# GpSimd instead of VectorE makes the low part of ten steps in a kernel of mixed dense and sparse experts

### What is the reference?

```python
def _L0_ffn_ref(hidden_states, gate_weight, gate_up_proj, down_proj):
    x = hidden_states.reshape(-1, H)                      # H = 256
    probs = softmax(x @ gate_weight.T)                    # 32 experts
    top_vals, top_idx = jax.lax.top_k(probs, TOP_K)       # 8, then cut at a cumulated 0.8
    combine = ...                                         # weight of each expert for each token
    def body(acc, params):
        w_gu, w_d, ce = params
        g, u = jnp.split(x @ w_gu.T, 2, axis=-1)          # 96 + 96 columns
        h = jax.nn.silu(g) * u
        return (acc + h @ w_d.T * ce[:, None], None)
    out, _ = jax.lax.scan(body, jnp.zeros_like(x), (gate_up_proj, down_proj, combine.T))

x = x + 0.5 * _L0_ffn_ref(_layernorm(x), ...)
x = x + _L0_attn_ref(_layernorm(x), ...)
x = x + 0.5 * _L0_ffn_ref(_layernorm(x), ...)
```

### What does the change do?

In steps 1 to 10 of the second dense block, in both passes, `h_lo` is made by GpSimd (the function `low` of its program, which exists in the kernel before but is never called there) and not by VectorE. The waits of TensorE and of VectorE on these ten results go to GpSimd's semaphore. Nothing else changes.

```diff
         def low_on_pool(i, f):
-            return False
+            return i == 1 and 1 <= f <= 10
```

### What does the profiler show before the change?

One profiled execution on the slowest core, in us unless ns is written; L12 is line 12 of the kernel. 1 busy time (PEld: TensorE's weight loads), 2 busy tenths in 40 slices (PEclk: granted clock), 3 DMA queues, 4 the chain that ended last, 5 costly groups with the idle time before them and its releaser, 6 DMA issues. The chain is left out here.

```text
span 2320.4 us, 45077 instructions
## 1 busy us (share of the span) xinstructions
PE 2016.9 (87%) x15568; PEld 1338.4 (58%) x15568; DVE 1632.7 (70%) x3673; ACT 1182.5 (51%) x2232; POOL 796.8 (34%) x645
## 2 busy tenths in 40 slices
PE   6989998889996883898989889844899999889998
PEld 3646665556564552676777777634565665555655
DVE  6786676667874773788888888733568676666885
ACT  3543235553322772788888888721342334564322
POOL 3436740007642441223322233211231763003661
PEclk9999999999998995999999999967899999999999
DMA  4551118971211447111111110033020113995120
GB/s 173 203 175 58 57 41 192 214 191 47 62 34 51 163 154 254 35 47 48 41 41 43 52 41 24 13 132 114 19 64 27 39 50 90 211 213 129 53 65 25
DMA packets 249554, 213.82 MB, mean 92 GB/s; under 512 B 154252, under 2 KB 213204, under 8 KB 249392
## 3 DMA queue, kind: packets, MB, share of 16 engines
q1 hardware_dynamic: 226352, 173.82, 26.9%
q0 software_dynamic: 18432, 21.07, 3.2%
q10 hardware_dynamic: 4608, 16.78, 1.8%
HBM read 93.99 MB, written 113.34 MB: 89 GB/s over the span
## 5 line engine op out<-in xcount | busy, mean ns | idle before, releaser
L825 PE MATMUL ffn_gu<-ffn_x_hi,w_cut 128*128 128x512 bf16 x1920 | 614.8, 382 | 5.5 <-ACT ffn_sg L647 3.1
L647 ACT ACTIVATE ffn_sg<-ffn_gu 128x512 f32<-128x512 f32 x240 | 143.0, 596 | 538.8 <-PE ffn_gu L825 538.7
L1849 ACT ACTIVATE scan_arena<-scan_ps 128x512 bf16<-128x512 f32 (+4 forms) x640 | 329.4, 579 | 78.1 <-PE scan_ps L1920 50.6
L825 PE MATMUL ffn_gu<-ffn_x_lo,w_cut 128*128 128x512 bf16 x960 | 366.8, 382 | 0.0
L563 POOL DMA_INDIRECT ffn_arena<-ys,ffn_r_idx x192 | 206.4, 1075 | 457.4 <-DMA ys<-ffn_slot_temps 366.5
L863 PE MATMUL ffn_out<-w_cut,ffn_h_hi 128*128 128x256 bf16 x1920 | 327.7, 273 | 18.9 <-DVE ffn_h_lo L1164 18.3
L1149 DVE TENSOR_TENSOR ffn_su<-ffn_sg,ffn_gu 128x512 f32<-128x512 f32 x240 | 164.5, 686 | 216.0 <-PE ffn_gu L825 207.7
L825 PEld LDWEIGHTS ffn_gu<-ffn_x_hi,w_cut 128*128 128x128 bf16 x1920 | 190.4, 99 | 211.8 <-issue 11.0
L863 PE MATMUL ffn_out<-w_cut,ffn_h_lo 128*128 128x256 bf16 x960 | 261.8, 273 | 0.0
L1920 PE MATMUL scan_ps<-scan_arena 128*128 128x128 bf16 x2688 | 238.7, 220 | 13.6 <-ACT scan_arena L1849 9.5
L555 POOL DMA_INDIRECT xs<-ffn_arena,ffn_r_idx x192 | 197.8, 1030 | 128.4 <-issue 85.3
(11 more groups left out here) (255 smaller groups left out, 3830.3 us busy)
## 6 DMA issues: line engine op xcount, KB each, us to landing
ys<-ffn_slot_temps SPq DMA_DIRECT2D x128, 256.0 KB, 3.2
xs<-ffn_arena ACTq DMA_DIRECT2D x32, 512.0 KB, 2.8
cols<-qkv_cols SPq DMA_DIRECT2D x8, 1536.0 KB, 5.3
ffn_slot_temps<-ffn_w_dram SPq DMA_DIRECT2D x12, 768.0 KB, 5.1
rows<-qkv_rows SPq DMA_DIRECT2D x8, 1036.0 KB, 8.4
scan_rows<-rows SPq DMA_DIRECT2D x32, 259.0 KB, 2.9
scan_cols<-cols SPq DMA_DIRECT2D x32, 256.0 KB, 2.7
ffn_slot_temps<-down_s_dram SPq DMA_DIRECT2D x16, 384.0 KB, 3.5
```

The costliest lines, as they stand in the source:

```text
L647: nc.scalar.activation(sg[:, f % 2, :], g_ps[f % 2][:, :], ACT.Silu)\
L825: ins = nc.tensor.matmul(out[:, :], w(v, f, a, kk), xp[:, b.j, kk, :], start=(kk == 0 and n == 0), stop=(kk == KK - 1 and n == 2))
L1849: return nc.scalar.activation(out, in_, ACT.Copy, scale=scale)
```

### How long did it take before?

| | before |
|---|---|
| time, median of 3 runs (us) | 2322.97 (2321.29 to 2322.97) |
| profiled execution's own time (us) | 2322.16 |
| its span in the profile (us) | 2320.4 |
| mean granted TensorE clock, share of full speed | 0.962 |
| TensorE matmul busy, share of span | 2016.9 us, 87% |
| VectorE busy | 1632.7 us, 70% |
| ScalarE busy | 1182.5 us, 51% |
| GpSimd busy | 796.8 us, 34% |
| `h_lo` on VectorE (L1164) | 240 times, mean 744 ns |
| TensorE idle until an `h_lo` (L863) | 18.3 us in total, 17 times |

### What was predicted before the run?

TensorE was taken to set the pace, except where VectorE's routing makes the low part late. The sum was 2323.0 - 3.2 + 10.6 = 2330.4 us; the prediction was 2330.5 us, range 2325 to 2336.

### What happened to the run time?

Run time stayed within half a per cent, up by 0.49%.

| | before | after |
|---|---|---|
| time, median of 5 runs each (us) | 2322.97 (2321.29 to 2324.49) | 2333.51 (2331.92 to 2337.51) |
| ratio to before | | 1.0049, 95% interval 1.0037 to 1.0060 |
| profiled execution's own time (us) | 2322.16 | 2337.51 |
| its span (us) | 2320.4 | 2335.6 |

The change made the kernel slower by 10.5 us between the medians (0.45%); the ratio is estimated as 1.0049, and its interval stands for 8.6 to 13.9 us. The profiled execution after is the slowest of its five, so the two profiles differ by more (15.2 us of span) than the medians do. Of that, 2.55 us are there when the second dense block of the first pass begins, ahead of the first instruction that the change moves: one and the same matmul (L850) starts at 148.96 us before and at 151.51 after.

What follows compares the result with a forecast made beforehand.

Steps and rivals of the forecast that it cites:

- two waits of TensorE on the low part: Second dense block, one wait in each pass, 2.35 and 0.86 us: both should go, minus 3.2 us in all.
- stop twice for 5.3 us at the transposes: Third block's transposes, each pass: TensorE waits for normalized rows behind low part, scatter issues and root; 10.6 us in all.
- the scatter would end little later: End of the scatter: little later, because GpSimd waits for the third block's successor anyway; no size given.
- the routing on VectorE might be held up a little: Moved steps of the second dense block: VectorE's routing may be delayed while GpSimd works; no size given.
- a microsecond or two: TensorE after the new idle time: its clock may fall, adding this much; left out of the sum.
- The forecast of + 7.4 us: Whole kernel: removed waits, minus 3.2 us, and two new stops, plus 10.6 us, taking 2323.0 to 2330.4 us.

### Why was the prediction right in its cause and short in one term?

The main cause of the outcome: GpSimd executed its instructions in the order of its program, and the square root for the third block's norm stands there behind the first eight issues of the scatter. With the low part (`h_lo`) of step 10 ahead of the scatter, these issues begin 1.4 us after the high part (`h_hi`) of step 10 is made and no longer when the indices are ready, the root comes late, VectorE's normalization waits for it (6.6 us), and TensorE stops at the transposes of the third block for 4.68 us in the first pass and 4.57 us in the second. With the root alone moved ahead of the scatter, and all else as in the change, the kernel took 2318.64 us; with the late start alone, and all low parts on VectorE, it took 2335.95 us, against 2322.21 before in both cases. The first shows that the order is needed for the loss, the second that it is enough.

- The prediction said that two waits of TensorE on the low part, 2.35 and 0.86 us, would go, minus 3.2 us. This was right: both are gone in the trace after, and the kernel that keeps the change but has the root moved gained 3.6 us. The gain was larger than the waits: with steps 1 to 4 alone on GpSimd it was 5.3 us, and in its profile the steps 0 to 6 were 5.0 us shorter over both passes, since the clock no longer fell after the longer wait either (granted clock 1.00 for 0.67 in the 5 us behind it). The prediction had put no clock on this side of its sum.
- It said that TensorE would stop twice for 5.3 us at the transposes. The stops were 4.68 and 4.57 us, 9.25 in all for 10.6. Two durations were smaller. The eight issues up to the root took 1819.77 - 1809.70 = 10.07 us for 10.58. The low part took 1.16 us on GpSimd, where 1.53 had been read from one subtraction of the same shape; in the trace of the kernel before, the median of all 20 of these was 1.17 us (minimum, median and maximum in ns):

```profile
L527 POOL TENSOR_TENSOR ffn_x_lo<-ffn_xT,ffn_x_hi x20: 1146/1169/1606, 14.7 to 2174.6; 128x512 bf16<-128x512 f32 x20
```

- It said that the scatter would end little later. It ends no later than the rest: its last issue in the first pass starts at 333.46 us before and at 341.23 after, plus 7.77 us, and the matmul of step 15 behind the stop (L850) moved from 213.15 to 220.92, by the same 7.77. Two short waits of the sparse stages for scattered rows (L893), 0.9 and 0.5 us, are in the profile after and not in the one before, so the late scatter may have had a small price. It is not seen in the total: where the second dense block of the second pass begins, the shift is 7.46 us (L850, 1756.06 and 1763.52).
- It said that the routing on VectorE might be held up a little while GpSimd works. It was: beside one of the moved low parts a product took 1.10 us for 0.26 (rows in the section on the hardware). No wait of TensorE in the two blocks came of it.
- The step that was short: "a microsecond or two" for TensorE's clock, which was not put into the sum. After each stop the clock fell, and the following step took 6.99 and 6.81 us for 4.34: 5.1 us in all. With the measured terms the sum is - 5.0 + 9.25 + 5.1 = 9.4 us, or 10.8 us with the 3.6 us that the kernel with the root moved gained in place of the 5.0; the measured 10.5 lies between. Without the clock on either side it is - 3.2 + 9.25 = 6.1 us. The forecast of + 7.4 us came as near as it did in part because its errors offset each other: the stops were 1.35 us too long, and the clock was left out both of the loss (5.1 us) and of the gain (1.8 us).

What the change does not explain: the 2.55 us by which the profiled execution after was late when the block began, and two falls of the clock in it after the wait on step 0, which the change does not touch. From the end of that wait to the next L850 matmul TensorE took 5.58 us in both passes after, and 3.90 before. The same fall came in one pass of the kernel with the late start alone and in one pass of that with the root moved, so it does not go with the stops. Without these 2.55 and 3.36 us the two profiles differ by 9.3 us, beside the 10.5 of the medians.

### What carries over to other kernels?

Before work is put on an engine that has time to spare, look at what stands behind it in that engine's program and who waits for that: here a 1.06 us root behind 10 us of issues decided the outcome, and not the 1.16 us operation that was moved. The cheap cure is to move the small producer ahead of the long run of issues, or to move only those steps that end before that run would have begun; both turned 10.5 us lost into 3.6 to 5.3 us gained. A stop of TensorE is priced by its idle time and the slower step behind it: here four stops of 4.5 to 4.7 us cost 6.3 to 7.3 us each. And a duration is better read from all instructions of a shape than from one row.

### What did the runs show of the hardware?

After a stop of 4.6 us TensorE's granted clock was 0.58 and 0.56 over the next 5 to 6 us, in both passes; that added about half of the idle time again (2.65 and 2.47 us). With the late start alone, behind stops of 4.67 and 4.51 us, it was 2.23 and 1.75 us. After shorter waits the fall is not certain: after 2.17 us of idle time in the second pass before, the clock stayed at full speed, and after 2.18 us at the same place in the kernel after, it was 0.66. After 2.63 to 2.64 us at that place in the first pass the clock fell in two of the five profiled executions. What decides it these runs do not show. Before, then after:

```profile
1762.00:1767.00 5.00, 5.00 (x34) 3.09 (x32) 4.59 (x14) 1.43 (x3) 0.00 (x0) 1.00 0.00 0
```

```profile
1769.00:1774.00 5.00, 5.00 (x22) 2.54 (x20) 3.65 (x12) 1.47 (x3) 1.16 (x1) 0.66 0.00 0
```

GpSimd and VectorE hold each other up, but not in every instruction. In the kernel after, first pass:

```profile
158.31 1.16 POOL L538 TENSOR_TENSOR ffn_h_lo<-ffn_h,ffn_h_hi 128x512 bf16<-128x512 f32 x1 [1.89 <-ACT ffn_h_hi L653]
158.88 0.25 DVE L1044 TENSOR_REDUCE ffn_r_tot<-ffn_r_vals 128x12 f32<-128x96 f32 x1
159.16 0.34 DVE L1049 TENSOR_SCALAR ffn_r_tot<-ffn_r_tot 128x12 f32<-128x12 f32 x1
159.43 2.12 POOL L550 TENSOR_TENSOR ffn_d_cut<-ffn_slot_temps,ffn_d_cut 96x1024 bf16<-96x1024 f32 x1
159.54 0.23 DVE L1050 RECIPROCAL ffn_r_tot<-ffn_r_tot 128x12 f32<-128x12 f32 x1
159.80 1.87 DVE L1054 TENSOR_TENSOR ffn_r_cum_a<-ffn_r_vals,ffn_r_tot 128x96 f32<-128x96 f32 x1
...
162.63 1.17 POOL L538 TENSOR_TENSOR ffn_h_lo<-ffn_h,ffn_h_hi 128x512 bf16<-128x512 f32 x1 [1.08 <-ACT ffn_h_hi L653]
162.83 1.10 DVE L1059 TENSOR_TENSOR ffn_r_kept<-ffn_r_vals,ffn_r_keep 128x96 f32<-128x96 f32 x1
```

VectorE's reduce and reciprocal run at their usual length beside a GpSimd instruction, while its products of two operands in SBUF, 0.26 us each in the kernel before, take 1.87 and 1.10 us and end as GpSimd ends (161.67 against 161.55 us, 163.93 against 163.80). Only the second stands beside a moved low part; the GpSimd instruction beside the first (L550) is in the kernel before too. A `TENSOR_SCALAR` with one operand of 12 elements per partition was held up as well: 0.34 us here, until the low part ended, and 1.66 us beside L550 in the kernel before, for 0.17 elsewhere. It seems to work the other way too: in the kernel before, a GpSimd subtraction of the same shape as the low part took 1.53 us, with a median of 1.17 for all 20 of them; it began at 292.24 us, while VectorE's own `h_lo` was running (from 292.06, for 0.69 us). The Trainium skill, SBUF — State Buffer, section Who interferes with whom, says that the two share a port pair as a lock, and that a VectorE instruction with two SBUF inputs contends with a GpSimd instruction that reads SBUF while one with a single SBUF input outside certain modes does not; the products, the reduce and the reciprocal above agree. Whether the `TENSOR_SCALAR` ran in such a mode, no run here shows. The Trainium skill, GPSIMD Engine Reference, section 3.1, gives about 2.6 cycles at 1.2 GHz for an element with two inputs, by which 512 elements would take an estimated 1.11 us; the measured 1.16 us agrees.
